# Reordered projections, gathers and table loads in a fused cross-attention and linear-attention kernel on eight cores

## The chip, the cores and the metric

The kernel runs on the eight cores of one Trainium2 chip, two dies of four cores. Each core has five engines with their own queues: TensorE (PE), VectorE (DVE), ScalarE (ACT), GpSimd (POOL) and SyncE (SP), which only starts DMAs here. The time of a run is the device time of the slowest core, in microseconds (us). Lower is better.

## What is computed

The input x has 4 positions of 512 rows of 512 columns. The first half multiplies the layer-normalised x by a context matrix after both have been rounded to an 8-bit float of one scale for the whole tensor, the second half is a small attention over the four positions with heads of 32 value columns and a gate.

```python
x_dq = fp8_quant_dequant(layernorm(x))             # one scale: 448 / max|.|
c_dq = fp8_quant_dequant(ctx_2048)
x1 = x + einsum('bmk,bkn->bmn', x_dq, c_dq)
u = layernorm(x1)                                  # l: the position, 0 to 3
y = silu(u_prev * conv_w[:, 0] + u * conv_w[:, 1])
q, k, v, g = silu(y @ Wq), y @ Wk, y @ Wv, y @ Wg
q, k = rotate(q, k)                                # by position
choice = argmax(softmax(v . router_w), -1)         # one of two, per head
o[l] = sum over m <= l with the same choice of
       (q[l] . k[m]) * 16**-0.5 * score[l] / count[l] * v[m]
out = x1 + (silu(g) * layernorm_per_head(o)) @ Wout
```

## The kernel before

**Work and layout.** Every core owns 64 rows of each position, that is two tiles of 128 rows: own tile 0 holds positions 0 and 1, own tile 1 holds positions 2 and 3. Since both scales are maxima over whole tensors, every core also reads all of x and of the context and takes its own maximum of each; nothing is sent between cores. The first 37 us are these loads and maxima, and the change leaves them alone.

**No scheduler.** Each engine's program is written out by hand, as a list of small functions called one after the other. An engine executes its list in order, and waits are on counting semaphores. An instruction that waits holds up all that stand behind it on its engine. What sets the order around the change is the order of these calls: ACT's list at L318 to L359, DVE's at L616 to L664, POOL's at L741 to L760 and PE's at L920 to L950.

**From the context's scale to x1.** The scale `sc` is ready at the end of DVE's L458. ACT then rounds the context to 8 bits, one position at a time (`ctx_z_round`, L257: 2048 columns for each of the 128 partitions, the product of the scale with `craw`, with the function Identity). DVE makes two correction terms of each position (`ctx_a_round`, L461, and `ctx_c_round`, L465). PE multiplies all three by the turned rows (`attend`, L803): 8 matmuls for `z`, 8 for `a`, 8 for `c`, for two positions at a time. It waits for both positions' `ctx_z` before the first `z`. DVE adds x and takes the row statistics (`add_x1`, L480), POOL takes the inverse root (`pow`, L743) and DVE normalises (`normalise`, L490). PE turns the result (`turn_x1`, L833), ACT makes the first position's `y` from it (`silu_first`, L265) and the scaled copies for the convolution (`tap_here`, L273), DVE does the convolution (`convolve`, L495).

**The second own tile.** Its rows are rounded on DVE by `round_up` (L438) and `round_down` (L443), turned by PE in `turn_own` (L787) and copied out of PSUM by ACT in `take_own` (L253); DVE scales the copies (`scale_own`, L470).

**ACT's tables.** ACT's functions come in table sets, and the compiler puts an ACT_TABLE_LOAD ahead of an instruction whose function is not in the set that it takes to be loaded. In the kernel before there are three: at the start, at L328 ahead of a one-column SiLU (`silu_warm`) that stands before `silu_first`, and at L355 ahead of a one-column square root.

**Projections and the tail.** `project_qk`, `project_v` and `project_g` (L853 to L881) multiply y by the three weights, 8 matmuls for each position and weight, each in two passes for float32. ACT takes them out of PSUM (`take_qk`, `take_v`, `take_g`). The routing choices come from v: `choices`, `count_...` and `claims` on POOL (L710 to L739), `share_of` on DVE. DVE rotates (`turn`), takes dot products (`dot`), and sums values (`pick`, `weigh`) to `o`. The head variances are `square_o` on ACT, `head_squares` on DVE and `head_powers` on POOL (L749, an inverse root by `pow`), for the last position a square root on ACT. `gate` and `norm` make `z`, `turn_z` turns it, and `project_rows` and `project_halves` (L895, L907) make the output.

**Filler matmuls.** `keep_warm` (L777) and `keep_on` (L781) are matmuls of identity matrices whose result is not used; PE has them where it would otherwise stand still.

Of the kernel before, what the change touches and what calls it, by code (L numbers as in the profile page):

```python
# [10 lines left out]
def xattn_ffn_kernel(nc: bass.Bass, x, ctx, mask, w_qk, w_v_turned, w_g, w_o, w_taps, w_routes, c_ident, c_centre,  # L11
# [5 lines left out]
    ACT = mybir.ActivationFunctionType  # L17
    AX = mybir.AxisListType.X

    P, TILES, D = x.shape  # L20
    L = ctx.shape[0]
    K = D // P
# [21 lines left out]
    with ExitStack() as es:  # L44
# [72 lines left out]
        ps_mask = bank[4], bank[5]  # L117
        ps_xq = bank[4], bank[5]
        ps_wv = bank[2], bank[3], bank[6], bank[7]
# [82 lines left out]
        def _(act):  # L202
# [50 lines left out]
            def take_own(t):  # L253
                act.wait_ge(s_xqT, t + 1)
                nc.scalar.activation(xqT[:, 0, t, :], ps_xq[t][:, 0:K * P // 2].bitcast(bf16), ACT.Copy).then_inc(s_xqe, 1)

            def ctx_z_round(l):  # L257
                nc.scalar.activation(ctx_z[:, l, :], craw[:, l, :], ACT.Identity, scale=sc[:, 0:1],  # L258
                                     saturate=True).then_inc(s_ctx_z, 1)

# [53 lines left out]
            def take_zT(l):  # L314
                act.wait_ge(s_zT, l + 1)
                nc.scalar.activation(zT[:, l, :], ps_zT[l][:, 0:HALF], ACT.Copy).then_inc(s_zTe, 1)

            take_own(0)  # L318
            act.wait_ge(s_sc, 1)
            ctx_z_round(0)  # L320
            ctx_z_round(1)
            ctx_z_round(2)
            for u in range(4):
                take_wv(u)
            ctx_z_round(3)
            take_own(1)
            take_wv(4)
            nc.scalar.activation(silu_warm[:, :], mhalf[:, 0:1], ACT.Silu)  # L328
            silu_first()
            tap_here(0)  # L330
# [11 lines left out]
            silu_y(3)  # L342
            take_g(0)
            take_qk(2)
            take_v(2)
            square_o(0, 2)
            take_qk(3)
            take_g(1)
            take_v(3)
            square_o(2, 1)  # L350
# [11 lines left out]
        def _(dve):  # L362
# [258 lines left out]
            out_scale()  # L621
            round_up(1)
            round_down(1)
            add_x1(0)
            normalise(0)
# [15 lines left out]
            weigh(0)  # L641
            weigh(1)
            turn(2)
            dot(2, 1)
            share_of(2, 1)
            head_squares(0, 2)
            pick(2)
            weigh(2)
            dot(3, 1)
            gate(0, 2)  # L650
            norm(0, 2)
            share_of(3, 1)
            head_squares(2, 1)
            gate(2, 1)
# [12 lines left out]
        def _(pool):  # L667
# [87 lines left out]

            head_powers(0, 2)
            choices(3, 1)
            count_fourth()
            claims(3)
            head_powers(2, 1)  # L760

        @block.tensor
        def _(pe):
# [17 lines left out]
            def keep_on(n):  # L781

                pe.wait_ge(s_x1, 1)
                for _ in range(n):
                    nc.tensor.matmul(ps_qk[0][:, 0:P], ident16[:, :], ident16[:, :], start=True, stop=True)

            def turn_own(t):  # L787
                pe.wait_ge(s_xq, t + 1)
                pe.wait_ge(s_mask, t + 1)
                dst = ps_xq[t][:, :].bitcast(bf16)  # L790
                for k in range(K):
                    ins = nc.tensor.transpose(dst[:, k * P:(k + 1) * P], xq[:, t, k * P:(k + 1) * P], ident16[:, :])
                ins.then_inc(s_xqT, 1)
# [9 lines left out]
            def attend(ls, parts):  # L803

                t = ls[0] // 2
                for of in parts:
                    part_, ready, i = {"z": (ctx_z, s_ctx_z, 0), "a": (ctx_a, s_ctx_a, 1), "c": (ctx_c, s_ctx_c, 2)}[of]
                    pe.wait_ge(ready, ls[-1] + 1)
                    pe.wait_ge(s_xqe if of == "z" else s_xqs, t + 1)
                    for k in range(K):  # L810
                        for l in ls:
                            at = slice(k * P + l % 2 * TOK, k * P + (l % 2 + 1) * TOK)
                            ins = nc.tensor.matmul(ps_x[t][rows(l % 2), :], xqT[:, i, t, at], part_[:, l, k * D:(k + 1) * D],  # L813
                                                   start=of == "z" and k == 0, stop=of == "c" and k == K - 1)
                if "c" in parts and ls[-1] % 2:
                    ins.then_inc(s_AO, 1)
# [16 lines left out]
            def turn_x1(t):  # L833
                pe.wait_ge(s_xn, t + 1)
                if t == 0:
                    pe.wait_ge(s_xqe, 2)
                for k in range(K):
                    ins = nc.tensor.transpose(xnT(k, 2 * t, 2 * t + 2), xn[:, t, k * P:(k + 1) * P], ident[:, :])
                    if k % 2:
                        ins.then_inc(s_xnT, 1)  # L840
# [81 lines left out]
            attend((0, 1), "zac")  # L922
            turn_own(1)
            for u in range(4, 8):
                centre_wv(u)
            keep_on(6)
            turn_x1(0)
            keep_on(5)
            project_qk(0)
# [4 lines left out]
            turn_x1(1)  # L934
            project_g(0)
            project_qk(2)
            project_v(2)
            project_qk(3)
            project_g(1)
            project_v(3)  # L940
            project_g(2)
# [4 lines left out]
            project_rows()  # L946
            turn_z(2)
            turn_z(3)
            project_halves(2)
# [63 lines left out]
```

## Time and profile before

| what | us |
|---|---|
| runs, median (lowest to highest of 3) | 91.23 (91.22 to 91.25) |
| the profiled execution, its own time | 90.98 |
| span of its slowest core, core 2 | 88.9 |
| span of core 3, the second slowest | 88.6 |
| spans of the other six cores | 87.2 to 88.0 |
| busy on core 2: PE, DVE, ACT, POOL | 56.1, 66.6, 45.2, 28.4 |

A span is the time from a core's first to its last instruction; the run's own time is 2.1 us more than the longest of them. The profile gives one row for each group of instructions: its start in us from the start of the span, how long it took, the engine, the line of the code, output and input, and how often it stands there. A bracket at the end tells how long the engine was idle before it and what released it. The granted clock is the share of TensorE's full 2.4 GHz: 1.00 is 2.4 GHz, 0.50 is 1.2 GHz.

### The profile page before, as it was taken

How to read it: one execution, taken by the hardware profiler on the slowest of the kernel's cores; microseconds unless marked ns; L12 is line 12 of the kernel's file. 1: busy time of each engine (PE TensorE's matmuls, PEld its weight loads, DVE VectorE, ACT ScalarE, POOL GpSimd, SP SyncE). 2: the span in 40 equal slices, each digit the busy share in tenths (PEclk: the TensorE clock that was granted, in tenths of full speed). 3: DMA queues.
4: the chain of work that ended last, by engine and by line, in shares of the span. 5: the costliest groups of instructions: out<-in, count | busy, mean ns of one | idle time of the engine just before them, and what ended most of it. 6: DMA issues, size and time to landing. Idle time of an engine off the chain costs nothing.

```text
span 88.9 us, 1363 instructions; the slowest of 8 cores (87.2 to 88.9 us)
## 1 busy us (share of the span) xinstructions
PE 56.1 (63%) x465; PEld 38.8 (44%) x465; DVE 66.6 (75%) x139; ACT 45.2 (51%) x110; POOL 28.4 (32%) x46
## 2 busy tenths in 40 slices
PE   0690000000000999694996899999999999947970
PEld 0210000000000999592485776766788764304530
DVE  1071983899999999699987997879898995974110
ACT  0609099676950066299999950229243326541000
POOL 0002944869200248700001000014134996930000
PEclk9999999999999999999999999999999999998598
DMA  2999999989999999899500000040000000001111
GB/s 33 326 162 294 307 313 332 227 230 402 424 332 241 312 355 286 283 383 354 236 26 0 0 7 0 20 98 0 0 7 0 0 0 0 0 0 62 64 59 59
DMA packets 3640, 13.85 MB, mean 156 GB/s; under 512 B 817, under 2 KB 1457, under 8 KB 2481
## 3 DMA queue, kind: packets, MB, share of 16 engines
q1 hardware_dynamic: 3344, 13.69, 48.0%
q10 hardware_dynamic: 290, 0.08, 0.5%
q8 instruction: 4, 0.07, 0.3%
q14 instruction: 2, 0.02, 0.0%
HBM read 12.98 MB, written 0.52 MB: 152 GB/s over the span
## 4 chain that ended last, share of the span: by engine, by line
PE 25%; DVE 20%; DMA 15%; ACT 15%; POOL 13%; issue 4%; POOLq 3%; SPq 1%; DVEq 0%
DMA X<-in_x 15%; PE bank L849 14%; ACT ctx_z L258 9%; DVE xmax L381 8%; PE bank L916 6%; POOL hrstd L753 4%; DVE cmax L387 4%; POOLq L44 3%; PE bank L813 3%; DVE hvar L584 2%; ACT Wv L263 2%; DVE bst L394 1%; POOL xq L694 1%; POOL val L693 1%; SPq L170 1%
## 5 line engine op out<-in xcount | busy, mean ns | idle before, releaser
L773 PE MATMUL bank<-ident,rmax 128*128 128x128 f32 x2 | 0.8, 486 | 22.1 <-DVE rmax L431 22.1
L235 ACT ACTIVATE squares<-X,nmean 128x512 f32<-128x512 f32 x16 | 11.1, 714 | 6.1 <-DVE nmean L399 6.0
L773 PEld LDWEIGHTS bank<-ident,rmax 128*128 128x128 f32 x2 | 0.5, 310 | 23.8 <-issue 23.8
L381 DVE TENSOR_REDUCE xmax<-squares 128x2 f32<-128x1024 f32 x8 | 9.5, 1207 | 0.3 <-ACT squares L235 0.3
L387 DVE TENSOR_REDUCE cmax<-craw 128x1 f32<-128x1024 f32 x8 | 9.3, 1208 | 0.0
L394 DVE BATCH_NORM_STATS2 bst<-X 128x6 f32<-128x512 f32 x6 | 3.9, 686 | 6.5 <-DMA X<-in_x 6.5
L849 PE MATMUL bank<-Wqk,y 128*64 128x256 f32 x64 | 7.7, 381 | 0.6 <-ACT y L271 0.6
L849 PE MATMUL bank<-Wv,y 128*64 128x264 f32 x64 | 7.9, 386 | 0.0
L779 PE MATMUL bank<-ident 128*128 128x128 bf16 x98 | 7.8, 257 | 0.0
L258 ACT ACTIVATE ctx_z<-craw,sc 128x2048 fp8e4<-128x2048 f32 x4 | 7.8, 1998 | 0.0
L849 PE MATMUL bank<-Wg,y 128*64 128x256 f32 x64 | 7.7, 382 | 0.0
L779 PEld LDWEIGHTS bank<-ident 128*128 128x128 bf16 x98 | 7.7, 120 | 0.1
L743 POOL TENSOR_TENSOR ln<-ln,mhalf 128x1 f32<-128x1 f32 x2 | 1.1, 548 | 19.8 <-DVE ln L488 19.8
L753 POOL TENSOR_TENSOR hrstd<-hvar,mhalf 128x16 f32<-128x16 f32 (+1 forms) x2 | 6.3, 3126 | 0.2
L849 PEld LDWEIGHTS bank<-Wqk,y 128*64 128x64 f32 x64 | 5.3, 137 | 2.2 <-issue 1.0
L685 POOL TENSOR_TENSOR tree<-X 128x512 f32<-128x512 f32 x4 | 5.1, 1270 | 3.7 <-DMA X<-in_x 3.7
L849 PEld LDWEIGHTS bank<-Wv,y 128*64 128x64 f32 x64 | 5.5, 137 | 1.5
L849 PEld LDWEIGHTS bank<-Wg,y 128*64 128x64 f32 x64 | 5.1, 137 | 1.7 <-issue 0.3
L767 PE MATMUL bank<-mask_row,ones 1*64 1x512 f32 x8 | 3.7, 1066 | 3.0 <-DMA mask_row<-in_mask 3.0
L916 PE MATMUL bank<-Wo,X 128*64 128x256 f32 x32 | 5.4, 510 | 0.0
L462 DVE TENSOR_SCALAR ctx_a<-craw,sc 128x2048 fp8e4<-128x2048 f32 x4 | 5.1, 1281 | 0.1
L678 POOL TENSOR_TENSOR xm<-xm,X 128x512 f32<-128x512 f32 x2 | 2.5, 1259 | 8.0 <-ACT xm L241 8.0
(129 smaller groups left out, 122.8 us busy)
## 6 DMA issues: line engine op xcount, KB each, us to landing
X<-in_x SPq DMA_DIRECT2D x3, 1024.0 KB, 13.7
craw<-in_ctx SPq DMA_DIRECT2D x4, 512.0 KB, 22.0
craw<-in_ctx SPq DMA_DIRECT2D x2, 1024.0 KB, 21.6
X<-in_x SPq DMA_DIRECT2D x2, 512.0 KB, 5.7
Wvt<-in_w_v_turned SPq DMA_DIRECT2D x1, 1024.0 KB, 26.3
Wqk<-in_w_qk SPq DMA_DIRECT2D x1, 1024.0 KB, 23.7
Wg<-in_w_g SPq DMA_DIRECT2D x1, 1024.0 KB, 24.9
Wo<-in_w_o SPq DMA_DIRECT2D x1, 1024.0 KB, 26.6
```

The costliest lines, as they stand in the source:

```text
L235: ins = nc.scalar.activation(squares[:, n % 3, i % PARTS, :], X[:, i, :], ACT.Square, bias=nmean[:, i:i + 1], accum_out=None if c in MOMEN ...
L258: nc.scalar.activation(ctx_z[:, l, :], craw[:, l, :], ACT.Identity, scale=sc[:, 0:1], saturate=True).then_inc(s_ctx_z, 1)
L381: nc.vector.tensor_reduce(xmax[:, c * PARTS:(c + 1) * PARTS], squares[:, n % 3, :, :], AX, ALU.max).then_inc(s_xmax, 1)
L387: return nc.vector.tensor_reduce(cmax[:, h:h + 1], craw[:, h // 2, h % 2 * width:(h % 2 + 1) * width], AX, ALU.max, apply_absolute_value=True)
L394: ins = nc.vector.bn_stats(bst[:, i, :], X[:, c * PARTS + i, :])
L462: nc.vector.tensor_scalar(ctx_a[:, l, :], craw[:, l, :], sc[:, 0:1], 0.5, ALU.mult, ALU.mult, saturate=False).then_inc(s_ctx_a, 1)
L685: link(nc.gpsimd.tensor_tensor(here[:, :, :], X[:, at, 0:D // 2], X[:, at, D // 2:], ALU.add))
L753: nc.gpsimd.tensor_tensor(hrstd[:, those, :], hvar[:, those, :], mhalf[:, 0:n * HEADS].rearrange("p (l h) -> p l h", l=n), ALU.pow).then_i ...
L767: ins = nc.tensor.matmul(ps_mask[l // 2][rows(l % 2), :], ones[:, 0:TOK], mask_row[:, l, :], start=True, stop=True)
L779: nc.tensor.matmul(ps_spare[:, 0:P], ident16[:, :], ident16[:, :], start=True, stop=True)
L849: ins = nc.tensor.matmul(ps[rows(h), 0:width], y[:, l // 2, k, rows(l % 2)], w[:, k, h * width:(h + 1) * width], start=k == 0, stop=k == K ...
L916: ins = nc.tensor.matmul(ps_out[l][rows(c), 0:HALF], zT[:, l, j * P + h * TOK:j * P + (h + 1) * TOK], Wo[:, b, c * HALF:(c + 1) * HALF], s ...
```

## The change

It reorders calls and cuts one rounding in two. In the order in which a core comes to it:

- ACT's one-column SiLU moves from just ahead of `silu_first` to the place ahead of `take_own(0)`.
- `ctx_z_round` can take a part of the columns. Position 1 is rounded in two halves, and `attend` waits for each half (the counter now counts fourths of a position).
- DVE's `round_down(1)` goes behind `add_x1(0)`.
- PE's `turn_own(1)` goes from behind the first `attend` to behind `turn_x1(0)`, where 5 filler matmuls were, and writes another bank, so `turn_x1(0)` no longer waits for `take_own(1)`. ACT's `take_own(1)` goes behind `silu_first`.
- PE's projections of positions 2 and 3 come in the order v, q and k, v, q and k, g; ACT takes them in that order.
- POOL does `choices(3, 1)` and `count_fourth` ahead of `head_powers(0, 2)`.
- DVE gates positions 0 and 1 one at a time, and takes shares and head squares earlier, dots later.
- Three filler matmuls stand between `turn_z(2)` and `turn_z(3)`.

```diff
-        ps_xq = bank[4], bank[5]
+        ps_xq = bank[4], bank[1]
...
+            def ctx_z_round(l, first=0, end=K):
+                at = slice(first * D, end * D)
+                nc.scalar.activation(ctx_z[:, l, at], craw[:, l, at], ACT.Identity, scale=sc[:, 0:1],
+                                     saturate=True).then_inc(s_ctx_z, end - first)
...
+            nc.scalar.activation(silu_warm[:, :], mhalf[:, 0:1], ACT.Silu)
             take_own(0)
             act.wait_ge(s_sc, 1)
             ctx_z_round(0)
-            ctx_z_round(1)
+            ctx_z_round(1, 0, 2)
+            ctx_z_round(1, 2, 4)
             ctx_z_round(2)
             for u in range(4):
                 take_wv(u)
             ctx_z_round(3)
+            take_wv(4)
+            silu_first()
             take_own(1)
-            take_wv(4)
-            nc.scalar.activation(silu_warm[:, :], mhalf[:, 0:1], ACT.Silu)
-            silu_first()
...
+            add_x1(0)
             round_down(1)
-            add_x1(0)
...
+            def keep_on_late(n):
+
+                pe.wait_ge(s_zTe, 1)
+                for _ in range(n):
+                    nc.tensor.matmul(ps_zT[0][:, 0:P], ident16[:, :], ident16[:, :], start=True, stop=True)
...
+                    if of != "z":
+                        pe.wait_ge(ready, ls[-1] + 1)
                     pe.wait_ge(s_xqe if of == "z" else s_xqs, t + 1)
                     for k in range(K):
+                        if of == "z" and k % 2 == 0:
+                            pe.wait_ge(ready, ls[-1] * K + k + 2)
...
-                if t == 0:
-                    pe.wait_ge(s_xqe, 2)
```

**ACT, from the first own tile's copy to the first y.** Names: `xqT<-bank` is `take_own`, `Wv<-bank` is `take_wv`, `y<-bank,taps` is `silu_first`. Before:

```order
L255 ACTIVATE xqT<-bank4 128x512 [waits s_xqT]
L258 ACTIVATE ctx_z<-craw,sc 128x2048 [waits s_sc]
L258 ACTIVATE ctx_z<-craw,sc 128x2048 x2
...
L258 ACTIVATE ctx_z<-craw,sc 128x2048
L255 ACTIVATE xqT<-bank5 128x512 [waits s_xqT]
L263 ACTIVATE Wv<-bank2 128x264 [waits s_W]
L328 ACT_TABLE_LOAD
L328 ACTIVATE silu_warm<-mhalf 128x1
L271 ACTIVATE y<-bank4,taps 128x64 [waits s_xnT,s_taps]
```

And in the changed kernel:

```order
L319 ACT_TABLE_LOAD
L319 ACTIVATE silu_warm<-mhalf 128x1
L255 ACTIVATE xqT<-bank4 128x512 [waits s_xqT]
L259 ACT_TABLE_LOAD [waits s_sc]
L259 ACTIVATE ctx_z<-craw,sc 128x2048
L259 ACTIVATE ctx_z<-craw,sc 128x1024 x2
L259 ACTIVATE ctx_z<-craw,sc 128x2048
...
L259 ACTIVATE ctx_z<-craw,sc 128x2048
L264 ACTIVATE Wv<-bank2 128x264 [waits s_W]
L272 ACT_TABLE_LOAD [waits s_xnT]
L272 ACTIVATE y<-bank4,taps 128x64 [waits s_taps]
L272 ACTIVATE y<-bank4,taps 128x64
```

One table load became three. The second stands behind the wait for the scale, and the third behind the wait for `turn_x1(0)`.

**PE, from the first attend to the second.** Before (`centre_wv`, keep_on, `turn_x1`, keep_on, the projections):

```order
L813 MATMUL bank<-ctx_c,xqT 64x512 x8
L792 MATMUL bank<-ident,xq 128x128 x4
L829 MATMUL bank<-centre,Wvt 128x132 x8
L785 MATMUL bank<-ident 128x128 x6
L838 MATMUL bank<-ident,xn 128x128 x4
L785 MATMUL bank<-ident 128x128 x5
L849 MATMUL bank<-Wqk,y 64x256 x8
```

And in the changed kernel:

```order
L825 MATMUL bank<-ctx_c,xqT 64x512 x8
L841 MATMUL bank<-centre,Wvt 128x132 x8
L788 MATMUL bank<-ident 128x128 x6
L848 MATMUL bank<-ident,xn 128x128 x4
L801 MATMUL bank<-ident,xq 128x128 x4
L859 MATMUL bank<-Wqk,y 64x256 x8
```

The four transposes of the second own tile stand where the five fillers were.

**POOL, the routing of positions 2 and 3 and the head powers.** Before (`claim` is `claims`, `hvar` and `hrstd` are `head_powers`, `wins` to `cnt` are `choices` and `count_fourth`):

```order
L738 TENSOR_TENSOR claim<-same,weight 128x24 [waits s_weight]
L752 TENSOR_SCALAR hvar<-hvar 128x16 [waits s_hvar]
L753 TENSOR_TENSOR hrstd<-hvar,mhalf 128x16 [waits s_pool]
L714 TENSOR_SCALAR wins<-craw 128x8 [waits s_ve]
L718 TENSOR_TENSOR agree<-wins 128x32 [waits s_pool]
L721 TENSOR_SCALAR same<-agree 128x32 [waits s_pool]
L732 TENSOR_TENSOR pairs<-same 128x16 [waits s_same]
L733 TENSOR_TENSOR cnt<-pairs 128x8 [waits s_pool]
L738 TENSOR_TENSOR claim<-same,weight 128x32 [waits s_weight]
```

And in the changed kernel:

```order
L741 TENSOR_TENSOR claim<-same,weight 128x24 [waits s_weight]
L717 TENSOR_SCALAR wins<-craw 128x8 [waits s_ve]
L721 TENSOR_TENSOR agree<-wins 128x32 [waits s_pool]
L724 TENSOR_SCALAR same<-agree 128x32 [waits s_pool]
L735 TENSOR_TENSOR pairs<-same 128x16 [waits s_same]
L736 TENSOR_TENSOR cnt<-pairs 128x8 [waits s_pool]
L755 TENSOR_SCALAR hvar<-hvar 128x16 [waits s_hvar]
L756 TENSOR_TENSOR hrstd<-hvar,mhalf 128x16 [waits s_pool]
L741 TENSOR_TENSOR claim<-same,weight 128x32 [waits s_weight]
```

The count of the fourth position now comes ahead of the first `pow` of 16 columns instead of behind it.

## Rows read from the trace of the kernel before

**Rows 1.** Spans and granted clocks of two of the eight cores.

```profile
core 2: 88.9 us, clock 0.977
core 3: 88.6 us, clock 0.998
```

**Rows 2.** Timeline of ACT, core 2: start, us, engine, line, operation, count, idle before.

```profile
37.30 0.60 ACT L255 ACTIVATE xqT<-bank 128x512 bf16<-128x512 bf16 x1 [2.47 <-PE bank L792]
37.79 5.78 ACT L258 ACTIVATE ctx_z<-craw,sc 128x2048 fp8e4<-128x2048 f32 x3
...
47.36 1.28 ACT L328 ACT_TABLE_LOAD   x1
...
48.76 0.91 ACT L271 ACTIVATE y<-bank,taps 128x64 f32<-128x64 f32 x4
```

**Rows 3.** Timeline of PE, core 2, around the first and second attend.

```profile
41.73 1.05 PE L813 MATMUL bank<-ctx_z,xqT 128*64 128x512 fp8e4 x8 [1.27 <-ACT ctx_z L258]
...
43.48 1.03 PE L813 MATMUL bank<-ctx_c,xqT 128*64 128x512 fp8e4 x8
...
46.79 0.50 PE L785 MATMUL bank<-ident 128*128 128x128 bf16 x6
47.71 0.66 PE L838 MATMUL bank<-ident,xn 128*128 128x128 f32 x4 [0.42 <-DVE xn L492]
...
49.21 1.95 PE L849 MATMUL bank<-Wqk,y 128*64 128x256 f32 x16 [0.56 <-ACT y L271]
...
54.46 1.06 PE L813 MATMUL bank<-ctx_c,xqT 128*64 128x512 fp8e4 x8
```

**Rows 4.** Timeline of DVE, core 2, the same stretch.

```profile
43.95 0.69 DVE L445 SCALAR_TENSOR_TENSOR xq<-mag,val 128x512 bf16<-128x512 bf16 x1
44.56 0.74 DVE L483 SCALAR_TENSOR_TENSOR x<-bank,sc,xm 128x512 f32<-128x512 f32 x1
...
47.11 0.55 DVE L492 TENSOR_SCALAR xn<-x,mv,ln 128x512 f32<-128x512 f32 x1 [0.67 <-POOL ln L743]
...
50.20 0.86 DVE L505 SCALAR_TENSOR_TENSOR conv<-bank,taps,conv 128x64 f32<-128x64 f32 x4
...
52.69 1.23 DVE L467 TENSOR_SCALAR ctx_c<-ctx_a 128x2048 fp8e4<-128x2048 fp8e4 x1
```

**Rows 5.** Timeline of POOL, core 2, the tail.

```profile
68.06 0.23 POOL L738 TENSOR_TENSOR claim<-same,weight 128x24 f32<-128x24 f32 x1 [0.58 <-DVE weight L541]
...
68.95 3.51 POOL L753 TENSOR_TENSOR hrstd<-hvar,mhalf 128x16 f32<-128x16 f32 x1
72.55 0.26 POOL L714 TENSOR_SCALAR wins<-craw 128x8 f32<-128x8 f32 x1
```

**Rows 6.** Timeline of DVE, core 2, the tail.

```profile
72.79 0.69 DVE L601 TENSOR_TENSOR X<-X,hrstd 128x512 f32<-128x512 f32 x1
74.50 0.20 DVE L539 RECIPROCAL share<-cnt 128x8 f32<-128x8 f32 x1 [1.02 <-POOL cnt L733]
...
75.49 0.18 DVE L553 SCALAR_TENSOR_TENSOR coef<-dots,claim 128x32 f32<-128x32 f32 x1
```

**Rows 7.** Timeline of PE, core 2, the tail.

```profile
79.04 0.44 PE L892 MATMUL bank<-ident,X 128*128 128x128 f32 x2 [0.62 <-DVE X L601]
80.47 0.44 PE L892 MATMUL bank<-ident,X 128*128 128x128 f32 x2 [0.99 <-DVE X L601]
80.84 5.36 PE L916 MATMUL bank<-Wo,X 128*64 128x256 f32 x32
```

**Rows 8.** The copy of position 2 on ACT, core 2.

```profile
79.56 0.36 ACT L316 ACTIVATE X<-bank 128x256 f32<-128x256 f32 x1
```

**Rows 9.** The last group of PE's timeline on core 1.

```profile
80.93 3.67 PE L916 MATMUL bank<-Wo,X 128*64 128x256 f32 x32
```

**Rows 10.** Windows of core 2: stretch, length, busy time of five engines, granted clock, DMA.

```profile
78.40:80.80 2.40, 0.79 (x5) 0.40 (x4) 2.10 (x6) 0.73 (x3) 0.06 (x1) 1.00 0.00 0
...
81.30:84.70 3.40, 3.40 (x20) 1.92 (x18) 0.43 (x1) 0.03 (x1) 0.00 (x0) 0.52 0.24 82
```

More of the change, by code:

```diff
@@ L255, in take_own @@
                 nc.scalar.activation(xqT[:, 0, t, :], ps_xq[t][:, 0:K * P // 2].bitcast(bf16), ACT.Copy).then_inc(s_xqe, 1)
-            def ctx_z_round(l):
-                nc.scalar.activation(ctx_z[:, l, :], craw[:, l, :], ACT.Identity, scale=sc[:, 0:1],
-                                     saturate=True).then_inc(s_ctx_z, 1)
+            def ctx_z_round(l, first=0, end=K):
+                at = slice(first * D, end * D)
+                nc.scalar.activation(ctx_z[:, l, at], craw[:, l, at], ACT.Identity, scale=sc[:, 0:1],
+                                     saturate=True).then_inc(s_ctx_z, end - first)
             def take_wv(u):
@@ L343, in _ @@
             take_g(0)
+            take_v(2)
             take_qk(2)
-            take_v(2)
             square_o(0, 2)
+            take_v(3)
             take_qk(3)
             take_g(1)
-            take_v(3)
             square_o(2, 1)
@@ L642, in _ @@
             weigh(1)
+            gate(0, 1)
             turn(2)
-            dot(2, 1)
             share_of(2, 1)
             head_squares(0, 2)
+            dot(2, 1)
             pick(2)
             weigh(2)
+            share_of(3, 1)
             dot(3, 1)
-            gate(0, 2)
+            head_squares(2, 1)
+            gate(1, 1)
             norm(0, 2)
-            share_of(3, 1)
-            head_squares(2, 1)
             gate(2, 1)
@@ L754, in head_powers @@
                                         mhalf[:, 0:n * HEADS].rearrange("p (l h) -> p l h", l=n), ALU.pow).then_inc(s_hrstd, 1)
-            head_powers(0, 2)
             choices(3, 1)
             count_fourth()
+            head_powers(0, 2)
             claims(3)
@@ L807, in attend @@
                     part_, ready, i = {"z": (ctx_z, s_ctx_z, 0), "a": (ctx_a, s_ctx_a, 1), "c": (ctx_c, s_ctx_c, 2)}[of]
-                    pe.wait_ge(ready, ls[-1] + 1)
+                    if of != "z":
+                        pe.wait_ge(ready, ls[-1] + 1)
                     pe.wait_ge(s_xqe if of == "z" else s_xqs, t + 1)
                     for k in range(K):
+                        if of == "z" and k % 2 == 0:
+                            pe.wait_ge(ready, ls[-1] * K + k + 2)
                         for l in ls:
@@ L922, in _ @@
             attend((0, 1), "zac")
-            turn_own(1)
             for u in range(4, 8):
@@ L927, in _ @@
             turn_x1(0)
-            keep_on(5)
+            turn_own(1)
             project_qk(0)
@@ L935, in _ @@
             project_g(0)
+            project_v(2)
             project_qk(2)
-            project_v(2)
+            project_v(3)
             project_qk(3)
             project_g(1)
-            project_v(3)
             project_g(2)
@@ L947, in _ @@
             turn_z(2)
+            keep_on_late(3)
             turn_z(3)
```

## The prediction

> **What bounds the kernel now.** I read the spans and granted clocks first. Core 2 is the slowest with 88.9 us, but its clock is 0.977; core 3 has 88.6 at 0.998 [rows 1]. The windows show where core 2 lost it: from 81.3 to 84.7 the granted clock is 0.52, that is the lower level of 1.2 GHz [rows 10]. Its last 16 matmuls took 5.36 us, where the same group on core 1 took 3.67 at full clock [rows 7, 9]. So the fall cost core 2 1.69 us, and without it core 3 would have been the slowest at 88.6. What takes time off core 2's fall alone is therefore worth 0.3 us at most here, and the sum has to be made for the pace of core 3. The eight cores do the same work with the same waits, shifted against each other, so I work out one shift on core 2's rows and add it to core 3's span.
>
> The chain of waits and the timelines of the engines then show three parts after the scale. From 37.9 to 44.5 ACT is on the path: it rounds the context without a gap [rows 2], and PE's first z waits 1.27 us for position 1 [rows 3]. From 49.2 to about 73 PE is on the path with its projections back to back; before it lies a wait for ACT's first y [rows 3]. In the tail POOL is on it: `pow` of 16 columns takes 3.51 us, the choices of position 3 queue behind it, and DVE waits 1.02 for them [rows 5, 6].
>
> **Part 1, the table load ahead of the context.** The early SiLU sits where ACT waits 2.47 us for the turned own tile [rows 2]; a load of 1.28 and a one-column instruction fit, so the first load costs nothing. But the next instruction with Identity is now behind a load of its own, which waits for the scale and stands behind `take_own(0)`. That copy ends at 37.90, the load then runs from 37.92 to 39.20, and the first `ctx_z` starts at 39.22 instead of 37.79 (two plain instructions overlapped by 0.11, a load doesn't): **+1.43**.
>
> **Part 2, z in halves.** Three roundings took 5.78, start to start about 1.89 [rows 2]. A half is 1024 columns. Between the copy of 512 in 0.60 and the whole of 2048 in 2.00 [rows 2] lies 1.07 for it; the copy has no scale to fetch, so I take 1.14 (bounds 1.0, half of the whole, and 1.3). The first half of position 1 ends at 39.22 + 1.89 + 1.14 = 42.25, the second at about 43.3. A matmul of `attend` takes 0.11 ((43.48 - 41.73)/16 [rows 3]). The last four z start at 43.33 and end at 43.77; after them come a and c as before, whose sides on DVE are ready. Before, the first c started 0.87 after a, and z started 41.73, so a started at 42.61. The attend ends **+1.16** later, at 45.67 instead of 43.48 + 1.03 = 44.51. The halves give back 0.27 of the 1.43.
>
> **Part 3, round_down behind x1's statistics.** `add_x1(0)` started at 44.56, right when the attend ended and `round_down`, 0.69 long from 43.95, was over [rows 3, 4]: both ended together, so moving one alone frees nothing. Now `add_x1` waits for the attend, at 45.70 to 45.72. In return `round_down` fits into the 0.67 that DVE waits for POOL's root [rows 4]; it may stick out by 0.05. So `normalise` and `turn_x1(0)` are at +1.16, the latter at 48.87.
>
> **Part 4, the third table load.** Before, the SiLU load ran from 47.36 to 48.64, beside `turn_x1(0)` at 47.71, and the first y could start at 48.76 [rows 2, 3]. Now the load itself waits for the first half of `turn_x1(0)`, ready about 0.42 after its start: 49.29. The load then ends at 50.59 and y starts at 50.61: **+1.85 for y**, and as much for PE's projections, 51.05 instead of 49.21. No other engine has work in that stretch that would take it back. The load's price in isolation is 1.30, of which 0.6 was waited for anyway before.
>
> The Trainium skill's ScalarE page (ScalarE: Activation LUTs, What ACT_TABLE_LOAD costs) puts a switch at 2.66 us, 1.28 for the load and 1.38 for a drain. Here the row of the load reads 1.28 and the next y starts 0.12 behind its end [rows 2], so the trace agrees with the first number and shows no room for the second. By the page's sum both loads on the path would cost 2.8 more.
>
> **Part 5, own tile 1 later.** Its transposes run in PE's idle time. ACT's copy (0.49) stands ahead of `tap_here(0)`, so the convolution starts at 50.20 + 1.85 + 0.35 = 52.4, and the last correction, before at 52.69 to 53.92, ends at 56.1. PE wants it for its c at 54.46 + 1.85 = 56.3 [rows 3, 4]. That is just hidden: slack 0.54 before, 0.2 now. If I am 0.3 off, PE waits 0.1. From here on everything is at +1.85, and the projections follow one another in any order.
>
> **Part 6, the tail, in times without the +1.85.** v(3) comes 3.5 us earlier (two projections of 1.73), so its choices are ready to run when claims(2) is done. With `dot` behind the shares, claims(2) starts some 0.7 earlier than its 68.06 and ends at 67.6 [rows 5]. The choices with their handover take 74.50 - 72.55 = 1.95 [rows 5, 6], so they end at 69.6, and `pow` runs from 69.94 to 73.45. `norm(0, 2)` waits for it: 73.55 instead of 72.79, **+0.76**, and with it `turn_z(0)` and `project_rows`. DVE goes on with pick(3) at 73.55 + 0.59 + 0.33 = 74.47 instead of 75.49 [rows 6]: **-1.02** for the last position's o, and z(3) is ready by 79.4 at the latest. PE is now the later one: `project_rows` ended 0.62 before `turn_z(2)` could start [rows 7], so of its +0.76 nearly all is taken up, `turn_z(2)` is at 79.05 to 79.2. The three fillers take 0.17. Behind it comes ACT's copy of 0.36 [rows 8] and `project_halves(2)` at 79.05 + 0.44 + 0.06 + 0.36 + 0.12 = 80.03 instead of 80.84: **-0.81** (between -0.6 and -1.0). The single gates cost DVE 0.07, inside its waits.
>
> **Sum at full clock:** +1.85 - 0.81 = +1.04 on core 3's 88.6 gives a span of 89.6, with 2.1 around it 91.7 for the profiled execution. The median of the runs is 0.25 above the profiled one, so 92.0.
>
> **Part 7, the clock.** PE had fillers on both sides of `turn_x1(0)`; the quiet stretch between the first six and the projections was 47.29 to 49.21, with four transposes and five fillers in it [rows 3]. Now it goes from about 47.8 to 51.05: 3.2 us with eight transposes (some 0.9 us of rows) and nothing else. There is a second one ahead of it: from the end of `centre_wv(3)` PE waits until 42.3 (1.27 before, 1.85 now) and again 0.6 between the halves. What a clock does after such a stretch is seen once: core 2 had 0.79 us of work in the 2.4 us from 78.4 to 80.8, and its clock fell at 81.3 for 3.4 us [rows 10]; the other seven cores had the same 2.4 us and kept theirs. The new stretch is longer by 0.8 and as thin, so I expect the fall on several cores, and what follows is work that PE alone bounds. Price: up to 1.69 [rows 7, 9], less (1.2) where the fall begins before 51.05. On core 3 it would give 89.6 + 1.2 to 1.7 = 90.8 to 91.3; if only others have it, cores 0.6 faster, 90.2 to 90.7. In return the tail has no gap from `project_rows` on, so the fall of core 2 there shouldn't recur.
>
> **Rivals.** (a) *The clock falls on one of the slower cores in the new quiet stretch*: spans 90.4 to 91.3, time 92.7 to 93.6. This is the likeliest, 0.62, taken at 93.0. (b) *No slow core falls*: 91.8 to 92.3, as the seven cores that kept their clock speak; 0.19. (c) *Falls in both quiet stretches, or the late table loads and DVE's used-up slack of part 5 add up*: 93.6 to 95; 0.09. (d) *Faster: the loads ahead of ctx_z and of the first y are not on the path*, because the set that the SiLU brings serves Identity as well and the changed kernel doesn't execute them. Then z starts at 40.9, the attend ends at 44.25 (-0.27), y starts at turn_x1's half, 47.87 instead of 48.76 (-0.9), and with the tail's -0.8 the shift is -1.7: core 3 at 86.9, time 89.2 to 89.6. It turns to a gain as soon as the two loads cost under 0.8 together. For it: the copy ahead of them, another plain function, needs none; against it: the instruction list has both loads, each with its wait. 0.06. By the Trainium skill (ScalarE: Activation LUTs, Table sets: the hidden batching unit) cheap functions such as identity and copy are in every set, which would make this case the rule; no row of this trace shows Identity after a SiLU. (e) *The tail gives over 1.5 and the clock holds*: within 0.2% of before; 0.04.
>
> **How the numbers follow.** Predicted 93.0, that of (a). The range 91.7 to 93.9 takes (a), (b) and the near side of (c). A measurement of this kernel can tell about 0.2%. Faster: (d) and a bit of (e), 0.07. Same: 0.03. Slower: 0.90.
>
> **What would show it.** Three table loads on ACT between the second own tile's first rounding and the first y, one of them between the scale and the first `ctx_z`, which then starts about 1.7 behind the scale; `add_x1(0)` waiting for PE; the first y 1.3 behind `turn_x1`'s half; PE idle over 1 us ahead of the first projection, and a granted clock of 0.5 somewhere between 50 and 55 on several cores; the choices of position 3 ahead of the long `pow`; the last `project_halves` right behind `turn_z(3)`. Wrong would be: no wait at the loads (d), a full clock throughout (b), or PE waiting for DVE's last correction.

## The result and the profile after

The changed kernel takes **94.51 us** (median of 4 runs, 93.75 to 94.81) against 91.22 for the kernel before on the same chip: ratio 1.0352, interval 1.0282 to 1.0421. It is slower, by 3.3 us; forecast were 93.0 and a range up to 93.9. In some executions of other kernels below, the kernel before among them, two or more cores of a die run at a granted clock of 0.81 from about 54 us to the end, and those executions are left out of every comparison of times, and the cores of those dies out of every count.

Spans and granted clocks of the profiled execution (93.75 us), four of the eight cores:

```profile
core 0: 88.6 us, clock 1.000
...
core 2: 90.6 us, clock 0.981
...
core 5: 88.1 us, clock 1.000
...
core 7: 91.7 us, clock 0.963
```

Two cores kept the full clock, five lost some of it once, and core 7 twice. I call such a loss, a stretch in which the granted clock is 0.5, a fall. So two things have to be kept apart: what a core loses at full clock, and what the clock adds. For the first, core 0. DVE's timeline there has the scale's row at 37.18, from which all later times can be counted:

```profile
37.18 0.16 DVE L460 RECIPROCAL sc<-sc 128x1 f32<-128x1 f32 x1
...
45.56 0.75 DVE L485 SCALAR_TENSOR_TENSOR x<-bank,sc,xm 128x512 f32<-128x512 f32 x1 [1.80 <-PE bank L825]
...
47.36 0.68 DVE L447 SCALAR_TENSOR_TENSOR xq<-mag,val 128x512 bf16<-128x512 bf16 x1
48.49 0.55 DVE L494 TENSOR_SCALAR xn<-x,mv,ln 128x512 f32<-128x512 f32 x1 [0.45 <-POOL ln L746]
```

ACT on core 0, against [rows 2]:

```profile
37.12 0.60 ACT L255 ACTIVATE xqT<-bank 128x512 bf16<-128x512 bf16 x1 [0.95 <-PE bank L801]
37.74 1.28 ACT L259 ACT_TABLE_LOAD   x1
39.03 5.97 ACT L259 ACTIVATE ctx_z<-craw,sc 128x2048 fp8e4<-128x2048 f32 x4
...
49.61 1.28 ACT L272 ACT_TABLE_LOAD   x1 [1.33 <-PE bank L848]
50.91 0.93 ACT L272 ACTIVATE y<-bank,taps 128x64 f32<-128x64 f32 x4
```

Both loads are on the path: each takes 1.28, and `ctx_z` and the first y start only behind their ends. POOL on core 0 shows what was not forecast, the one-column root at 0.93:

```profile
47.52 0.93 POOL L746 TENSOR_TENSOR ln<-ln,mhalf 128x1 f32<-128x1 f32 x1 [10.44 <-DVE ln L490]
```

PE on core 0, against [rows 3, 7]:

```profile
42.22 0.62 PE L825 MATMUL bank<-ctx_z,xqT 128*64 128x512 fp8e4 x4 [1.94 <-ACT ctx_z L259]
43.16 0.62 PE L825 MATMUL bank<-ctx_z,xqT 128*64 128x512 fp8e4 x4 [0.32 <-ACT ctx_z L259]
...
49.09 0.66 PE L848 MATMUL bank<-ident,xn 128*128 128x128 f32 x4 [1.25 <-DVE xn L494]
49.59 0.39 PE L801 MATMUL bank<-ident,xq 128*128 128x128 bf16 x4
51.37 1.95 PE L859 MATMUL bank<-Wqk,y 128*64 128x256 f32 x16 [1.39 <-ACT y L272]
...
76.54 0.66 PE L902 MATMUL bank<-ident,X 128*128 128x128 f32 x4 [1.04 <-DVE X L603]
...
81.36 0.44 PE L902 MATMUL bank<-ident,X 128*128 128x128 f32 x2
81.63 0.33 PE L794 MATMUL bank<-ident 128*128 128x128 bf16 x3
81.80 0.39 PE L902 MATMUL bank<-ident,X 128*128 128x128 f32 x2
82.27 3.67 PE L926 MATMUL bank<-Wo,X 128*64 128x256 f32 x32
```

In the kernel before the scale's row on core 2 is this one:

```profile
37.35 0.16 DVE L458 RECIPROCAL sc<-sc 128x1 f32<-128x1 f32 x1
```

Counted from the scale's row, in us, so that the different ends of the loads drop out:

| step | before, core 2 | after, core 0 | moved | forecast |
|---|---|---|---|---|
| add_x1(0) | 7.21 | 8.38 | +1.17 | +1.16 |
| normalise(0) | 9.76 | 11.31 | +1.55 | +1.16 |
| first y | 11.41 | 13.73 | +2.32 | +1.85 |
| first projection | 11.86 | 14.19 | +2.33 | +1.85 |
| c of the second attend | 17.11 | 19.44 | +2.33 | +1.85 |
| norm(0, 2) | 35.44 | 38.61 | +3.17 | +2.61 |
| project_halves(2) | 43.49 | 45.09 | +1.60 | +1.04 |
| end of the span (on cores that kept the clock) | 49.8 | 51.4 | +1.6 | +1.04 |

These distances are the same on all cores to a few hundredths wherever the clock is full; each row is a core's timeline less its scale's row. Now the clock, in windows of core 7, with the columns of [rows 10]:

```profile
39.80:42.10 2.30, 0.41 (x4) 0.21 (x2) 2.27 (x5) 2.30 (x3) 0.00 (x0) 1.00 0.74 278
42.10:43.90 1.80, 1.43 (x8) 0.54 (x10) 1.54 (x3) 1.80 (x2) 0.00 (x0) 0.67 0.36 146
43.90:46.10 2.20, 2.20 (x14) 0.94 (x12) 0.00 (x0) 2.20 (x6) 0.00 (x0) 0.50 0.15 63
46.10:49.20 3.10, 3.10 (x30) 2.44 (x26) 2.14 (x5) 2.11 (x2) 0.28 (x1) 1.00 0.00 0
49.20:52.80 3.60, 0.97 (x11) 0.76 (x11) 3.12 (x4) 1.78 (x4) 0.65 (x1) 1.00 0.00 0
52.80:56.30 3.50, 3.50 (x18) 2.55 (x20) 2.15 (x8) 2.89 (x12) 0.00 (x0) 0.52 0.00 0
```

PE does 0.41 us of work in 2.3, and its clock goes to 0.5 (1.2 GHz) from 42.7 to 46.1; it does 0.97 in 3.6, and the same comes from 52.9 to 56.3. The first fall hits the a and c matmuls and moves add_x1(0) to 9.86 behind the scale instead of 8.38, **1.48**. The second hits the first projections: from the first projection to the second attend's c it is 6.94 instead of 5.25, **1.69**. 51.4 + 1.48 + 1.69 = 54.57, and core 7's span ends 54.6 behind its scale. Of the five cores with one fall, cores 2 and 4 have the first (from 44.5 and 44.0), cores 1, 3 and 6 the second (from 51.3 to 52.2).

### The profile page after: what moved, and what is told of

Its sections match the earlier page's. It is cut to its first block, busy times and chain, and to the rows that moved or that the text cites. A ratio compares the mean times of both kernels' runs of the same rounds, so it can differ in the third digit from the quotient of the medians.

```text
span 91.7 us, 1365 instructions; the slowest of 8 cores (88.1 to 91.7 us)
## 1 busy us (share of the span) xinstructions
PE 57.0 (62%) x463; PEld 39.0 (43%) x463; DVE 67.4 (73%) x140; ACT 48.3 (53%) x113; POOL 28.1 (31%) x46
## 4 chain that ended last, share of the span: by engine, by line
PE 34%; DVE 19%; DMA 17%; ACT 10%; POOL 10%; issue 3%; SPq 2%; DVEq 0%; POOLq 0%; ACTq 0%
DMA X<-in_x 17%; PE bank L859 16%; PE bank L825 7%; ACT ctx_z L259 4%; PE bank L926 4%; PE bank L913 4%; DVE xmax L383 4%; POOL tree L688 3%; DVE cmax L389 2%; SPq L170 2%; POOL tree L689 2%; ACT L272 1%; ACT L259 1%; POOL xq L697 1%; POOL val L696 1%
## 5 line engine op out<-in xcount | busy, mean ns | idle before, releaser
L235 ACT ACTIVATE squares<-X,nmean 128x512 f32<-128x512 f32 x16 | 11.1, 714 | 5.8 <-DVE nmean L401 5.7
L859 PE MATMUL bank<-Wqk,y 128*64 128x256 f32 x64 | 9.3, 439 | 1.4 <-ACT y L272 1.4
L259 ACT ACTIVATE ctx_z<-craw,sc 128x2048 fp8e4<-128x2048 f32 (+1 forms) x5 | 8.0, 1652 | 0.0
L859 PEld LDWEIGHTS bank<-Wqk,y 128*64 128x64 f32 x64 | 6.2, 154 | 3.3 <-issue 1.5
L485 DVE SCALAR_TENSOR_TENSOR x<-bank,sc,xm 128x512 f32<-128x512 f32 x2 | 1.5, 752 | 5.0 <-PE bank L825 5.0
L469 DVE TENSOR_SCALAR ctx_c<-ctx_a 128x2048 fp8e4<-128x2048 fp8e4 x4 | 4.9, 1227 | 0.1
```

What stands on the lines that cost most here:

```text
L235: ins = nc.scalar.activation(squares[:, n % 3, i % PARTS, :], X[:, i, :], ACT.Square, bias=nmean[:, i:i + 1], accum_out=None if c in MOMEN ...
L259: nc.scalar.activation(ctx_z[:, l, at], craw[:, l, at], ACT.Identity, scale=sc[:, 0:1], saturate=True).then_inc(s_ctx_z, end - first)
L469: nc.vector.tensor_scalar(ctx_c[:, l, :], ctx_a[:, l, :], HW_MAX / 2, -HW_MAX / 2, ALU.min, ALU.max, saturate=False).then_inc(s_ctx_c, 1)
L859: ins = nc.tensor.matmul(ps[rows(h), 0:width], y[:, l // 2, k, rows(l % 2)], w[:, k, h * width:(h + 1) * width], start=k == 0, stop=k == K ...
```

## The experiments

All kernels ran beside the kernel before on the same chip. "Falls" counts the cores that had one ahead of the end of the span, by their mean clock (0.98 for one, under 0.97 for two).

### 1. The SiLU back in its old place

```diff
-            nc.scalar.activation(silu_warm[:, :], mhalf[:, 0:1], ACT.Silu)
             take_own(0)
...
             take_wv(4)
+            nc.scalar.activation(silu_warm[:, :], mhalf[:, 0:1], ACT.Silu)
             silu_first()
```

> The changed kernel with the one-column SiLU back where it was, directly ahead of the first y; all other parts of the change stay. Theory A (the two table loads on the path, and the quiet stretches of PE they make, are what costs): three loads in all instead of five, ctx_z starts 0.25 behind the scale's row instead of 1.6, the first attend ends 0.27 earlier than before the change, y at about -0.3, the tail gives 0.75, so about 90.2 us at full clock; up to 91.5 if a slow core's clock still falls. Rival B (own tile 1 turned and rounded later is what costs, the loads are covered): 93 or more.

Measured: **88.61 us**, ratio 0.9771 (0.9714 to 0.9827), 0 falls in 32. ACT on core 0, scale's row at 37.15:

```profile
37.60 5.96 ACT L259 ACTIVATE ctx_z<-craw,sc 128x2048 fp8e4<-128x2048 f32 x4
...
46.87 1.28 ACT L329 ACT_TABLE_LOAD   x1
48.16 0.20 ACT L329 ACTIVATE silu_warm<-mhalf 128x1 f32<-128x1 f32 x1
48.27 0.91 ACT L272 ACTIVATE y<-bank,taps 128x64 f32<-128x64 f32 x4
```

add_x1(0) is at 6.96 behind the scale (-0.25), y at 11.1 (-0.3), the spans end at 48.75 behind it (-1.05), as theory A had them. One line of the change is the whole loss: without it the rest of the change is 2.1 us faster than the kernel before by this ratio, and 2.6 in the repetition in experiment 6. Rival B is out: the later turn and copy of own tile 1 hold nothing up. The place of its `round_down` has a price of its own, which experiment 4 gives. The time is 1.6 under what the expectation gave; experiment 5 says why.

### 2. The early SiLU alone, and no loads at all

The same line moved in the kernel before:

> The kernel before with only the one-column SiLU moved ahead of the first own tile's copy. Theory A: one load ahead of ctx_z (about +1.4, less by what fits ahead of the scale if the load doesn't wait for it) and one behind turn_x1's first half (+0.7), so +1.8 to +2.1 at full clock, 93.0 to 93.3 us; with falls of the clock up to 95. Rival B: the loads are covered, 91.2 to 91.5.

Measured: 94.62, 96.48 and 96.70 us, falls on 26 of 32 cores, two or more on 17 of them, the late fall that the kernel before has too among them. At full clock z starts 5.81 behind the scale (+1.43) and y at 13.6 (+2.2), spans end 52.0 behind it (+2.2). The waits are those of theory A, 0.1 over its upper end of 2.1; with the clock, two of the three times are over its 95. The fillers around `turn_x1(0)` were still in this kernel, and the falls in the middle came all the same.

The changed kernel with the loads gone. It leaves out the saturation and takes half the scale (`hs`), so its output is not the reference's:

```diff
-                nc.scalar.activation(ctx_z[:, l, at], craw[:, l, at], ACT.Identity, scale=sc[:, 0:1],
-                                     saturate=True).then_inc(s_ctx_z, end - first)
+                nc.scalar.activation(ctx_z[:, l, at], craw[:, l, at], ACT.Identity, scale=hs[:, 0:1],
+                                     saturate=False).then_inc(s_ctx_z, end - first)
```

> The changed kernel with ctx_z rounded at half the scale and without saturation, so its z term has half its size and the output is not the reference's; DVE takes one more instruction of one column ahead of it. The function is then in the set that the SiLU brings, and the two table loads on the path are gone. Theory A: z starts 3.3 to 3.4 behind the scale's row (5.04 before), y starts right behind turn_x1's first half, at about 10.9 instead of 13.7, spans 48.5 to 48.7 behind the scale, no falls in the middle, 88.3 to 88.8 us. Rival B (the loads are not what costs): over 91.

Measured: 88.39 us, ratio 0.9756 (0.9693 to 0.9820), 0 falls in 32, spans 48.7 to 48.9 behind the scale; z is at 3.63 and y at 11.04, 0.2 and 0.1 later than expected. ACT on core 1:

```profile
37.38 0.60 ACT L256 ACTIVATE xqT<-bank 128x512 bf16<-128x512 bf16 x1 [0.97 <-PE bank L802]
37.87 5.97 ACT L260 ACTIVATE ctx_z<-craw,hs 128x2048 fp8e4<-128x2048 f32 x4
...
48.45 0.93 ACT L273 ACTIVATE y<-bank,taps 128x64 f32<-128x64 f32 x4 [1.34 <-PE bank L849]
```

No load stands between the copy and ctx_z, nor ahead of y. So it is the saturating form of Identity for which the compiler places a load behind a SiLU; for the plain form it places none. Rival (d) of the prediction had the right mechanism for an Identity without saturation, and this kernel needs saturation. An early SiLU would gain at most 0.1 to 0.2 us over the late one if that were solved (y at 11.04 against 11.11, 88.39 us against 88.53 to 88.61).

### 3. Fillers in the quiet stretches

```diff
+            keep_warm(28)
             attend((0, 1), "zac")
...
-            keep_on(6)
+            keep_on(24)
             turn_x1(0)
             turn_own(1)
+            keep_on(20)
```

> The changed kernel with 28 filler matmuls ahead of the first attend, 24 instead of 6 ahead of turn_x1(0) and 20 behind turn_own(1); nothing else. Theory A (the falls to 1.2 GHz come from PE's quiet stretches, and the rest of the loss is waits of 1.6 at full clock): no granted clock under 1 between 40 and 60 us on any core, and 92.8 us. Rival C (the falls come from something else, as the load on all eight cores, or fillers delay the real work): clocks still fall on several cores, 94 or more.

Measured: **91.17 us**, ratio 1.0042 (0.9999 to 1.0084), 0 falls in 72, and spans 51.4 behind the scale on every core: the waits of the changed kernel are untouched, the falls are gone. Against 94.51 that is 3.3 us for the clock alone. PE on core 0:

```profile
40.71 1.73 PE L782 MATMUL bank<-ident 128*128 128x128 bf16 x28
42.81 0.62 PE L825 MATMUL bank<-ctx_z,xqT 128*64 128x512 fp8e4 x4 [0.37 <-ACT ctx_z L259]
```

The time came out 1.6 below the 92.8 expected, although each core behaved as expected. So the base was wrong, not the waits (experiment 5).

With the first group of fillers alone:

> The changed kernel with 28 fillers ahead of the first attend only. Theory A (each quiet stretch brings its own falls): no fall begins between 42 and 46 us, falls between 50 and 54 us stay on some cores, at most one a core, 92.5 to 93.5 us. Rival (one stretch makes both): no falls at all, or both kinds.

Measured: 92.61 us in one execution, with a profile: no fall near 42 to 46, one from 51.7 on two cores. Counted over 12 cores, 6 had one fall and none had two. Windows of core 0:

```profile
39.80:42.10 2.30, 2.30 (x36) 2.18 (x34) 2.27 (x5) 2.30 (x2) 0.00 (x0) 1.00 0.97 281
...
49.50:51.70 2.20, 0.81 (x10) 0.65 (x10) 2.17 (x2) 1.75 (x4) 0.00 (x0) 1.00 0.00 0
51.70:55.10 3.40, 3.40 (x18) 2.42 (x20) 2.05 (x8) 2.91 (x12) 0.00 (x0) 0.52 0.02 5
```

The first stretch filled, its falls are gone and those of the second stay: each stretch makes its own. Twelve cores are too few for the share.

The opposite, the kernel before less its 6 and 5 fillers around turn_x1(0):

> The kernel before without the 6 and 5 filler matmuls around turn_x1(0). Nothing else moves, so PE's quiet stretch there becomes 2.3 us with four transposes in it, and full-clock spans stay 49.8 behind the scale's row. Theory A (thin stretches of PE bring the falls): a granted clock of 0.5 begins between 48 and 53 us on some cores, 91.5 to 93. Rival C (the falls of the changed kernel come from its loads or from DVE and ACT): no fall there, 91.1.

Measured: 91.19 us against 91.01, ratio 1.0084 (1.0028 to 1.0139), so between nothing and 1.3 us slower, with all distances behind the scale as before, on full-clock cores. No fall began in the middle on any core of the profiled execution; falls on 24 of 80 cores, about the share of the kernel before (98 of 352), and the profile has them from 80.7 to 81.8 on. **Theory A missed here**: this stretch, 2.3 us with four transposes in it, brought no fall, and the fillers that the kernel had there do nothing for the clock that shows. Rival C's 91.1 came, but its cause doesn't hold: with all loads in place, experiment 3's fillers took the falls away. So the falls of the changed kernel come with its longer waits, not with the five fillers taken out. Which length or how little work in a stretch is enough was not measured.

### 4. The root beside the rounding

```diff
             add_x1(0)
-            round_down(1)
             normalise(0)
+            round_down(1)
```

> The changed kernel with round_down(1) behind normalise(0) instead of between x1's statistics and normalise(0). Theory P (POOL's one-column root takes 0.93 instead of 0.55 because DVE's rounding runs beside it): the root's row is back at 0.55 and normalise(0) starts 2.55 behind add_x1(0) instead of 2.93, so every core's span gets 0.38 shorter (51.0 behind the scale's row instead of 51.4); the quiet stretches stay, so clocks fall as before and the time is 93.5 to 94.5. Rival Q (the root's length has nothing to do with DVE): 0.93 stays, normalise at 2.93.

Measured: 93.25 us, a little under the 93.5 to 94.5 expected; falls on 19 of 32 cores, as many as in the changed kernel, but four of them twice instead of seven. POOL and DVE on core 1, the scale at 37.32:

```profile
47.67 0.55 POOL L746 TENSOR_TENSOR ln<-ln,mhalf 128x1 f32<-128x1 f32 x1 [10.44 <-DVE ln L490]
```

```profile
48.26 0.55 DVE L494 TENSOR_SCALAR xn<-x,mv,ln 128x512 f32<-128x512 f32 x1 [0.67 <-POOL ln L746]
48.72 0.68 DVE L447 SCALAR_TENSOR_TENSOR xq<-mag,val 128x512 bf16<-128x512 bf16 x1
```

0.93 became 0.55, normalise(0) is 2.56 behind add_x1(0), and full-clock spans end 51.0 behind the scale, 0.4 less. Theory P holds to the hundredth: DVE's rounding slows POOL's root beside it by 0.38, and this put the missing 0.4 on the path.

### 5. The tail, and the base of the sum

The tail of the change in the kernel before:

> The kernel before with only the tail of the change: v ahead of q and k for positions 2 and 3, choices of position 3 ahead of the long pow, DVE's order of gates, shares and dots, three fillers between turn_z(2) and turn_z(3). Theory A: norm(0,2) 0.8 later, project_halves 0.75 earlier at full clock, 90.4 us. Rival D (the idle time of PE ahead of turn_z(0) grows to 1.0 and the gain is given back there): 91.0 to 91.3.

Measured: 88.90 us (88.73 to 89.47), ratio 0.9819 (0.9715 to 0.9924), 0 falls in 28. Spans end 49.05 behind the scale, 0.75 less, as forecast, but the time fell by 1.6 (by the ratio) to 2.0 (by the medians), and the 90.4 expected was too high. Without the three fillers between turn_z(2) and turn_z(3):

> The kernel with the tail of the change alone, less its three fillers between turn_z(2) and turn_z(3). Theory T (the falls at 80 to 82 us that set the time of the kernel before are gone because project_rows now runs up to turn_z(2) and project_halves follows at once): the falls stay away, spans 49.0 behind the scale, 89.0. Rival F (the fillers hold the clock): falls of 1.7 on some core in most executions, 90.5.

None of its times can be compared. Its 20 counted cores had no fall, and their spans end at the same 49.05 behind the scale. So the order did it, not the fillers: there is hardly a gap left between project_rows and project_halves. PE on core 5:

```profile
75.77 3.65 PE L910 MATMUL bank<-Wo,X 128*64 128x512 f32 x16
79.36 0.72 PE L899 MATMUL bank<-ident,X 128*128 128x128 f32 x4
80.27 3.67 PE L923 MATMUL bank<-Wo,X 128*64 128x256 f32 x32 [0.19 <-ACT X L316]
```

That this gap is the reason, and not something else in the order, is argued from the next run. Here are fillers alone, in the kernel before, in time that PE waits (`keep_on_late(n)` is n filler matmuls):

```diff
             project_rows()
+            keep_on_late(9)
             turn_z(2)
+            keep_on_late(14)
             turn_z(3)
```

> The kernel before with 9 fillers ahead of turn_z(2) and 14 ahead of turn_z(3) once more, on a chip where dies hold their clock, for its time. Theory A: the time of the kernel before holds about 1.3 us from a late fall on one of its cores, so 89.8 against 91.1. Rival: 91, no difference, since another core is as late by its loads.

Measured: **89.59 us** (89.30 to 89.90), ratio 0.9828 (0.9797 to 0.9859), 0 falls in 48. PE on core 2:

```profile
78.27 0.68 PE L791 MATMUL bank<-ident 128*128 128x128 bf16 x9
78.95 0.44 PE L898 MATMUL bank<-ident,X 128*128 128x128 f32 x2
79.23 0.94 PE L791 MATMUL bank<-ident 128*128 128x128 bf16 x14
80.38 0.44 PE L898 MATMUL bank<-ident,X 128*128 128x128 f32 x2 [0.21 <-DVE X L601]
80.75 3.67 PE L922 MATMUL bank<-Wo,X 128*64 128x256 f32 x32
```

The same work at the same distance behind the scale, and 1.6 us less. It had run before:

> The kernel before with 9 fillers ahead of turn_z(2) and 14 ahead of turn_z(3), in time that PE waits there. Theory A (one fall of some core's clock at 80 to 82 us is in most executions' time): no clock under 1 in the tail ahead of the end, spans 49.8 behind the scale on all cores, 89.8 instead of 91.1. Rival (the falls cost nothing on the slowest core, which is slow by its loads): 91.

One of those executions can be compared; it took 90.22, and the 28 counted cores had no fall. So 1.6 of the 91.2 us of the kernel before are a late fall on one of its eight cores. A core has it in 28% of its executions, which makes it 93% for one of eight (1 - 0.72 to the eighth, if they fall independently). Counted, 3 of 37 executions of the kernel before had no fall on any core, and these took 89.63 to 89.94. Even a kernel whose profile shows the fall on a single core pays for it nearly always.

### 6. Versions that beat both

The late SiLU, ctx_z of position 1 in one piece, round_down(1) behind normalise(0), 18 fillers:

> The changed kernel with the one-column SiLU back ahead of the first y, ctx_z of position 1 in one piece, round_down(1) behind normalise(0), and 18 instead of 6 fillers ahead of turn_x1(0). Theory A: z at 4.38 and add_x1 at 7.2 behind the scale as before the change, the root at 0.55, turn_x1 at 10.37, the SiLU load done by 10.8, y at about 10.9 (11.4 before the change, 11.1 with the late SiLU alone), the tail's 0.75: spans 48.5 behind the scale, 88.3 us. If the halves and the place of round_down matter otherwise than I think, it is not better than the late SiLU alone, 88.6.

Measured: 88.69 us and 0 falls in 48, where 88.3 was expected; spans 49.05 to 49.2 behind the scale, not 48.5. The first projection is at 11.43 as expected, but the c of the second attend is at 17.1 instead of 16.7. DVE's last correction and PE's c on core 1:

```profile
53.09 1.23 DVE L468 TENSOR_SCALAR ctx_c<-ctx_a 128x2048 fp8e4<-128x2048 fp8e4 x1
```

```profile
54.37 1.05 PE L824 MATMUL bank<-ctx_c,xqT 128*64 128x512 fp8e4 x8 [0.21 <-DVE ctx_c L468]
```

The correction ends at 54.32, and c starts at 54.37: this is the slack of part 5 of the prediction, used up, because y is 2.8 earlier than in the changed kernel and round_down still stands ahead of the correction in DVE's list. With round_down(1) ahead of add_x1(0), as before the change:

> The changed kernel with the one-column SiLU back ahead of the first y, ctx_z of position 1 in one piece and round_down(1) ahead of add_x1(0) as before the change; own tile 1 is still turned and copied later. Theory A: add_x1 at 7.2 behind the scale, the root at 0.55, y at 10.9, first projection at 11.4, the second attend's c at 16.7 without the 0.45 that the combined kernel waited for DVE there: spans 48.6 behind the scale, 88.3 us. Otherwise 88.6, as the late SiLU alone.

c is at 16.7 and the spans end 48.65 behind the scale, as expected, and none of 44 cores had a fall; but its three times that can be compared are 88.92, 89.77 and 90.01 us, not 88.3. So once more, beside the late SiLU:

> The changed kernel with the late SiLU, ctx_z of position 1 in one piece and round_down(1) ahead of add_x1(0), for its time: spans 48.65 behind the scale on the cores of the undisturbed die, 0.1 less than with the late SiLU alone, so 88.4 to 88.6.

> The changed kernel with only the SiLU back, beside the previous one on the same chip: 88.5 to 88.7, within 0.2 of it.

Measured: 89.28 us (88.62 to 89.55) for the first and **88.53** (88.28 to 88.93; ratio 0.9717, 0.9682 to 0.9751) for the second, 0 falls in 48 cores each; 88.4 to 88.6 was expected of the first, so it misses again. The spans of the first are the shorter ones (48.64 behind the scale against 48.75), but its own time is 2.1 to 3.3 us above its longest span, where the late SiLU alone has 1.8 to 2.1. What lies around the spans was not resolved, so the cause of that difference is open. The best version with the right output is the changed kernel with the SiLU back in its place.

## Why the prediction was wrong

The step that failed is the sum at the slowest core: it took one fall of the clock where that core has two, on a base that held a late fall unseen, and it put the root beside the rounding at nothing.

**What bounds the kernel** held for each core and failed for the time. I took core 3 with 88.6 at full clock as the base and called core 2's fall worth 0.3 us. Core 3's scale came at 38.78 in that execution, later than on the other cores (37.35 to 38.19). Its late loads stood in for a late fall of another core. The usual full-clock time of the kernel before is 89.6 (experiment 5), not the 91.0 that the sum of 92.0 stood on.

**Parts 1 to 3, the load ahead of ctx_z, the halves, add_x1:** right. add_x1(0) is 1.17 later, forecast 1.16.

**Part 3, round_down in the wait for the root:** wrong. "It may stick out by 0.05" was 0.38, because the root itself got longer beside it. The trace before had shown only that DVE was idle there, not what POOL does when it isn't.

**Part 4, the load behind turn_x1's half:** right within 0.1; y is 0.77 later from this step, forecast 0.69. In every kernel a load took 1.28, and the next instruction started 0.01 to 0.02 behind its end, so there is no room for the drain that the prediction quotes.

**Part 5, DVE's last correction:** hidden here, as forecast, and in experiment 6 it was 0.45 too late with DVE's list a little longer.

**Part 6:** the tail gave 0.73 to 0.75, forecast 0.81, norm(0, 2) was 0.84 later, forecast 0.76. There is luck in this: POOL's `pow` started 0.4 later than forecast, since the one-step row ahead of it took 0.79 and not 0.21, and then took 3.11 instead of the 3.51 of [rows 5]. That the tail would also end the late falls was said, and priced at 0.3 at most; with fillers alone in the kernel before it is worth 1.6, which is the excess of the base again and no further term.

**Part 7, the clock:** the step that decided the miss. The mechanism and each fall's price (1.4 to 1.7, forecast 1.2 to 1.7) were right, and both stretches were named. The sum took one fall, in the second stretch. In the changed kernel 12 of 32 cores had one and 7 of 32 had two. At 7 in 32 a core, one of eight would have two in 86% of executions if they fall independently, and all four executions had such a core: the case (c) that I gave 0.09 is the usual one for the slowest core. Falls cost 3.3 us (94.51 against 91.17), forecast 1.0. The miss of 1.5 is their 2.3, and 0.56 of the waits, less the 1.4 by which the base was high. Rivals (b) and (d) did not happen.

In numbers: 89.6 + 1.6 for the waits + 3.17 for two falls (1.48 + 1.69) = 94.4; measured 94.5.

## What to carry to other kernels

Look at where the compiler puts table loads after a move, and at which semaphore each waits for: a warm-up that looks free can put two loads on the path, and a function with saturation may need a load where its plain form needs none. Where the time is that of the slowest of eight cores, a fall that a core has in one of four executions is in nearly all of them on some core; make the sum from full-clock distances, and then ask for the worst core, not for the likeliest. Before closing a gap with fillers, see where the clock really falls: here 11 fillers in the middle of the kernel before held nothing that shows, and 23 at the end, in time that was waited for anyway, gave 1.6 us.

## What the runs showed of the hardware

Each fall ahead of the end of a span lasts about 3.4 us in the traces here (42.7 to 46.1, 52.9 to 56.3, and 81.3 to 84.7 before), and the same stretch of work takes it on some cores and not on others. A one-column root on POOL takes 0.55 us alone and 0.93 beside a 512-column rounding on DVE. An ACT_TABLE_LOAD takes 1.28 us and nothing behind it (37.74 to 39.02, then `ctx_z` at 39.03). The Trainium skill (ScalarE: Activation LUTs, Table sets: the hidden batching unit) has identity in every set; the runs agree for the plain form (no load in experiment 2) and not for the saturating one, which took a load of 1.28 us each way.
